# A four-stage graph network on one core: attention of the first stage turned once and masked by VectorE out of PSUM, with the periods of all engines laid out anew

## The diff under test

Stage a turns the masked attention once, without triangles. VectorE multiplies `expo_a` with the adjacency itself (128x128, row sum `edge_sum`), takes the diagonal of that with the identity, and makes `den_a` from one operation instead of two. TensorE turns one 128x128 block. VectorE, instead of ScalarE, reads it out of PSUM, twice through a broadcast, and multiplies it with the two triangles into `attn_ta`; since a turned upper triangle is a lower one, the product takes its halves in swapped order. ScalarE's copy, GpSimd's masks and their tiles go. The tables `ORDER`, `FIRST` and `SPLITS` are written anew for all engines.

```diff
 ORDER = {
-    "pe": "xcxxyybayyyayyyxcbxwbwccwwcwccwcaccdacayyyyyyyyawcbwxxxxcxxxcwbcxcxwccbccabwcwyybaxxxx",
+    "pe": "ccbwcwyybaxxxxcxxyyyyyayyyaxcbxxcwbcbwcwwccwccacwacadyyyyyyyyawcbwxxxxcxxxcwbwxccxabcc",
...
-                    for i in range(2):
-                        mm = nc.tensor.transpose(a1[:, 128 * i:128 * (i + 1)], attn_a[:, i, :], ident[:, :])
-                    mm.then_inc(ata_done[g], 1)
+                    nc.tensor.transpose(a1[:, 0:128], attn_a[:, :], ident[:, :]).then_inc(ata_done[g], 1)
                     yield
                     pe.wait_ge(*attn_ta_ready.at(g, k))
-                    product(a1[:, 0:D], [(attn_ta[:, i, :], sides[:, i, :]) for i in range(2)]).then_inc(ctx_a_done[g], 1)
+                    product(a1[:, 0:D], [(attn_ta[:, 1 - i, :], sides[:, i, :]) for i in range(2)]).then_inc(ctx_a_done[g], 1)
...
-                    act.wait_ge(*ata_done.at(g, k))
-                    copy(attn_ta[:, :, :], chunked(a1[:, 0:256]), scale=1.0).then_inc(attn_ta_ready[g], 1)
-                    yield
...
                     if l == 0:
-                        dve.wait_ge(*masks_a_ready.at(g))
+                        dve.wait_ge(*adj_loaded.at(g))
                     dve.wait_ge(*expo_a_ready.at(g, k))
-                    V.scalar_tensor_tensor(attn_a[:, :, :], expo_a[:, :].unsqueeze(1).to_broadcast([128, 2, 128]), 1.0,
-                                           adj_ul[:, :, :], op0=ALU.mult, op1=ALU.mult, accum_out=ul_sum[:, :])\
-                        .then_inc(attn_a_ready[g], 1)
-                    yield
-                    V.scalar_tensor_tensor(junk_a[:, :], expo_a[:, :], 1.0, adj_d[:, :], op0=ALU.mult, op1=ALU.mult,
+                    V.scalar_tensor_tensor(attn_a[:, :], expo_a[:, :], 1.0, adj_in[g % 4][:, :], op0=ALU.mult, op1=ALU.mult,
+                                           accum_out=edge_sum[:, :]).then_inc(attn_a_ready[g], 1)
+                    yield
+                    dve.wait_ge(*attn_a_ready.at(g, k))
+                    V.scalar_tensor_tensor(junk_a[:, :], attn_a[:, :], 1.0, ident[:, :], op0=ALU.mult, op1=ALU.mult,
                                            accum_out=d_sum[:, :]).then_inc(d_sum_ready[g], 1)
                     yield
-                    dve.wait_ge(*attn_a_ready.at(g, k))
-                    V.scalar_tensor_tensor(den0[:, :], z_sum[:, :], 1e-10, ul_sum[:, :], op0=ALU.mult, op1=ALU.add)\
-                        .then_inc(den0_ready[g], 1)
-                    dve.wait_ge(*d_sum_ready.at(g, k))
-                    dve.wait_ge(*den0_ready.at(g, k))
-                    V.tensor_tensor(den_a[:, :], den0[:, :], d_sum[:, :], ALU.add).then_inc(den_a_ready[g], 1)
+                    V.scalar_tensor_tensor(den_a[:, :], z_sum[:, :], 1e-10, edge_sum[:, :], op0=ALU.mult, op1=ALU.add)\
+                        .then_inc(den_a_ready[g], 1)
+                    yield
+                    dve.wait_ge(*ata_done.at(g, k))
+                    V.tensor_tensor(attn_ta[:, :, :], a1[:, 0:128].unsqueeze(1).to_broadcast([128, 2, 128]), upper_lower[:, :, :],
+                                    ALU.mult).then_inc(attn_ta_ready[g], 1)
                     yield
...
-            def mask_a(g):
-                pool.wait_ge(*adj_loaded.at(g))
-                if g:
-                    pool.wait_ge(*d_sum_ready.at(g - 1, 2))
-                P.tensor_tensor(adj_ul[:, 0, :], adj_in[g % 4][:, :], upper_lower[:, 0, :], ALU.mult)
-                P.tensor_tensor(adj_ul[:, 1, :], adj_in[g % 4][:, :], upper_lower[:, 1, :], ALU.mult)
-                P.tensor_tensor(adj_d[:, :], adj_in[g % 4][:, :], ident[:, :], ALU.mult).then_inc(masks_a_ready[g], 1)
-                yield
```

More of the change, by code:

```diff
@@ L19 @@
 ORDER = {
-    "pe": "xcxxyybayyyayyyxcbxwbwccwwcwccwcaccdacayyyyyyyyawcbwxxxxcxxxcwbcxcxwccbccabwcwyybaxxxx",
[L21 to L24, removed]
+    "pe": "ccbwcwyybaxxxxcxxyyyyyayyyaxcbxxcwbcbwcwwccwccacwacadyyyyyyyyawcbwxxxxcxxxcwbwxccxabcc",
+    "act": "bwbcacccbbacbcxbpcpcpwpwwccaccabcbcbwbppccbwppxbp",
+    "dve": "aaacancaccbcbcbbaccpbabcbbpbpjpjaajajpjaaacaamaiaiqicipaincncbcacczccazcbpbpbnbppzaapbbbpb"
+           "abppappbpaaaca",
+    "pool": "aqbcanbmba",
 }
 FIRST = {
[4 rows of a table removed]
[4 rows of a table added]
 }
 SPLITS = {
[L34 to L37, removed]
+    "act": [(0, 36), (0, 43), (1, 1), (1, 1), (1, 4), (1, 21), (1, 23), (1, 24),
+            (1, 27), (1, 27), (1, 30), (1, 33), (1, 37), (1, 37), (1, 43), (1, 47)],
+    "dve": [(1, 82), (1, 94), (1, 99), (2, 1), (2, 2), (2, 21), (2, 21), (2, 35),
+            (2, 45), (2, 49), (2, 57), (2, 69), (2, 69), (2, 72), (2, 82), (2, 86)],
 }
@@ L79, in gnn_stack_kernel @@
         hta_hi, hta_lo = sb("hta_hi", [128, CHUNKS, 128], f16), sb("hta_lo", [128, CHUNKS, 128], f16)
-        adj_ul, adj_d = sb("adj_ul", [128, 2, 128]), sb("adj_d", [128, 128])
-        expo_a, attn_a, junk_a = sb("expo_a", [128, 128]), sb("attn_a", [128, 2, 128]), sb("junk_a", [128, 128])
+        expo_a, attn_a, junk_a = sb("expo_a", [128, 128]), sb("attn_a", [128, 128]), sb("junk_a", [128, 128])
         attn_ta = sb("attn_ta", [128, 2, 128])
@@ L84, in gnn_stack_kernel @@
         self_part, ctx_a, scaled_a, affine_a = (sb(n, [128, D]) for n in ("self_part", "ctx_a", "scaled_a", "affine_a"))
-        row_max, neg_max, z_sum, ul_sum, d_sum, den0, den_a, r_den_a, diag_a = (
-            sb(n, [128, 1]) for n in ("row_max", "neg_max", "z_sum", "ul_sum", "d_sum", "den0", "den_a", "r_den_a",
+        row_max, neg_max, z_sum, edge_sum, d_sum, den_a, r_den_a, diag_a = (
+            sb(n, [128, 1]) for n in ("row_max", "neg_max", "z_sum", "edge_sum", "d_sum", "den_a", "r_den_a",
                                       "diag_a"))
@@ L158, in gnn_stack_kernel @@
         hta_hi_ready, hta_lo_ready = Signal("hta_hi_ready", 2), Signal("hta_lo_ready", 2)
-        masks_a_ready = Signal("masks_a_ready")
         ua_done, row_max_ready, neg_max_ready = Signal("ua_done", 2), Signal("row_max_ready", 2), Signal("neg_max_ready", 2)
         expo_a_ready, attn_a_ready, d_sum_ready = Signal("expo_a_ready", 2), Signal("attn_a_ready", 2), Signal("d_sum_ready", 2)
-        den0_ready, den_a_ready = Signal("den0_ready", 2), Signal("den_a_ready", 2)
+        den_a_ready = Signal("den_a_ready", 2)
         r_den_a_ready, diag_ready = Signal("r_den_a_ready", 2), Signal("diag_ready", 2)
@@ L696, in chain_a @@
                     V.reciprocal(r_den_a[:, :], den_a[:, :]).then_inc(r_den_a_ready[g], 1)
+                    yield
+                    dve.wait_ge(*d_sum_ready.at(g, k))
                     dve.wait_ge(*r_den_a_ready.at(g, k))
@@ L1005, in stream @@
                     yield from steps(g)
-            woven("pool", n=stream(start_a), l=stream(mask_a), a=stream(roots_a), m=stream(mask_b), b=stream(roots_b),
+            woven("pool", n=stream(start_a), a=stream(roots_a), m=stream(mask_b), b=stream(roots_b),
                   q=stream(mask_c), c=stream(roots_c))
```

## What the kernel has to compute

```python
u = einsum('bid,bjd->bij', h, h) / sqrt(D)
a = softmax(u, axis=-1)
delta = a * adjacency
attn = delta / (sum(delta, axis=-1, keepdims=True) + 1e-10)
hl, hs, hr = h @ wl.T + b_l, h @ ws.T + b_s, h @ wr.T + b_r
ctx = (attn * upper) @ hl + diagonal(attn)[..., None] * hs + (attn * lower) @ hr
h = relu(layernorm(ctx) * g + beta)
```

## Baseline

| | us |
|---|---|
| median of three runs | 3185.84 (3185.23 to 3186.56) |
| the profiled execution | 3186.09 |
| its span, first to last instruction | 3184.3 |
| PE busy | 3094.4 (97%) |
| DVE busy | 2685.0 (84%) |
| ACT busy | 1670.1 (52%) |
| POOL busy | 522.6 (16%) |

### Its profile

The page is one execution under the profiler, slowest core; times in us unless marked ns, Lnnn a source line. Parts: engine busy times, 40 slices in busy tenths (PEclk is TensorE's granted clock), DMA queues, the critical chain, the costliest instruction groups (busy, mean ns, idle before and its releaser), DMA issues.

```text
span 3184.3 us, 86264 instructions
## 1 busy us (share of the span) xinstructions
PE 3094.4 (97%) x34944; PEld 2411.7 (76%) x34944; DVE 2685.0 (84%) x7641; ACT 1670.1 (52%) x4437; POOL 522.6 (16%) x908
## 2 busy tenths in 40 slices
PE   4999999999999999999999999999999999999996
PEld 2777777777777777777777777777777777777774
DVE  5888888888888888888888888888888888888885
ACT  4455555555555555555555555555555555555553
POOL 1111111111111111111111111111111111111110
PEclk8999999999999999999999999999999999999997
DMA  5000000000000000000000000000000000000000
GB/s 172 11 8 13 9 11 13 8 13 13 8 13 13 7 13 14 7 13 13 8 13 13 7 13 13 7 13 10 11 13 8 13 13 8 13 13 8 13 7 6
DMA packets 37030, 47.73 MB, mean 15 GB/s; under 512 B 3679, under 2 KB 36635, under 8 KB 36635
## 3 DMA queue, kind: packets, MB, share of 16 engines
q1 hardware_dynamic: 30544, 33.31, 3.3%
q10 hardware_dynamic: 6090, 8.91, 0.9%
HBM read 29.59 MB, written 12.58 MB: 13 GB/s over the span
## 4 chain that ended last, share of the span: by engine, by line
PE 95%; ACT 2%; DVE 1%; issue 1%; POOL 0%; ACTq 0%; POOLq 0%
PE bank_a L270 27%; PE bank_c L270 23%; PE bank_b L270 20%; PE bank_c L314 7%; PE bank_b L301 4%; PE bank_c L444 4%; PE bank_b L308 2%; PE bank_b L314 2%; PE bank_c L460 1%; PE bank_c L461 1%; PE bank_c L459 1%; PE bank_a L347 1%; ACT htc_hi L565 1%; PE bank_b L397 1%; PE bank_a L314 1%
## 5 line engine op out<-in xcount | busy, mean ns | idle before, releaser
L579 ACT ACTIVATE prob<-score,neg_head_max 128x128 f32<-128x128 f32 x1536 | 489.0, 393 | 31.3 <-DVE neg_head_max L839 30.6
L270 PE MATMUL bank_c<-htc_hi,w_hi 128*128 128x128 f16 x2304 | 409.4, 219 | 0.0
L270 PE MATMUL bank_c<-htc_lo,w_hi 128*128 128x128 f16 x2304 | 409.3, 219 | 0.0
L270 PE MATMUL bank_c<-htc_hi,w_lo 128*128 128x128 f16 x2304 | 409.2, 219 | 0.0
L270 PE MATMUL bank_a<-w_hi,hta_hi 128*128 128x384 f16 x1152 | 377.4, 328 | 0.0
L270 PE MATMUL bank_a<-w_lo,hta_hi 128*128 128x384 f16 x1152 | 377.2, 328 | 0.0
L834 DVE SCALAR_TENSOR_TENSOR score<-bank_c,bias 128x384 f32<-128x384 f32 x512 | 280.0, 547 | 81.0 <-PE bank_c L444 80.8
L839 DVE TENSOR_REDUCE neg_head_max<-score 128x3 f32<-128x384 f32 x512 | 279.7, 546 | 8.9
L632 DVE SCALAR_TENSOR_TENSOR pt_lo<-bank_c,pt_hi 128x384 f16<-128x384 f32 x512 | 269.8, 545 | 2.2 <-ACT pt_hi L503 2.0
L936 POOL TENSOR_TENSOR rstd_b<-mean_var_b,plus_half 128x1 f32<-128x1 f32 x128 | 71.1, 555 | 1211.7 <-DVE mean_var_b L641 1211.7
L314 PE MATMUL bank_c<-ident,prob 128*128 128x128 f32 x1536 | 245.8, 276 | 9.5 <-ACT prob L579 9.3
(11 more groups left out here) (179 smaller groups left out, 8935.2 us busy)
## 6 DMA issues: line engine op xcount, KB each, us to landing
x_in<-x SPq DMA_DIRECT2D x64, 192.0 KB, 2.4
out<-y_out SPq DMA_DIRECT2D x64, 192.0 KB, 2.3
w_stage<-w_t ACTq DMA_DIRECT2D x8, 576.0 KB, 3.9
adj_in<-adj SPq DMA_DIRECT2D x64, 64.0 KB, 2.2
score<-w_t ACTq DMA_DIRECT2D x4, 576.0 KB, 3.8
prob<-w_t ACTq DMA_DIRECT2D x3, 576.0 KB, 4.0
norms<-norm_rows SPq DMA_DIRECT2D x8, 192.0 KB, 6.9
w_stage<-w_t SPq DMA_DIRECT2D x2, 576.0 KB, 5.4
```

The lines of the kernel that those rows point to most:

```text
L270: mm = nc.tensor.matmul(out_ap, a, b, start=first and i == 0, stop=last and i == len(pairs_of) - 1)
L579: ex = nc.scalar.activation(prob[:, j, c, :], score[:, j, c, :], ACT.Exp, bias=neg_head_max[:, j, c:c + 1])
```

## On the chip

Change in run time: -0.46%.

The changed kernel takes 3170.94 us (median of five runs, 3170.66 to 3171.57; the profiled execution 3170.94, its span 3169.2). Against the kernel before the ratio is 0.9954, with a 95% interval of 0.9943 to 0.9966: 14.9 us faster, where the forecast's sum was 12.2.

The account below looks back on a forecast made before the run. TensorE's own instruction time was taken as the price of a period. Terms -16.6 - 10.1 + 12.6 + 1.9 + 0 gave -12.2 us on 3186.09, hence 3173.6 us, range 3158 to 3192.

Parts of the forecast that it names:

- The transposes: TensorE, stage a: one turn of attn_a fewer per layer saves 0.16 and 0.10 us, 16.6 us over 64 graphs.
- The turn of adj: TensorE: moved behind the turns of node_c and node_a, it fills the wait for htc_hi; 10.1 us saved.
- The wait for attn_tb: TensorE, second layer: product of lin with attn_tb waits 0.2 us after attn_b's turn and ScalarE's copy; 12.6 us lost.
- The queue behind it: VectorE from attn_tb's stats to the last pt_lo against TensorE's work there: both 5.44 us; 0.03 us taken, 1.9 lost.
- affine_b: VectorE operation beside GpSimd's masks: 721 ns should fall near node_b's 609 once they go, returning up to 0.1 us.
- VectorE's load: Masked PSUM read adds at most 0.58 us a period, hidden by 6.7 us idle: 0; if uncovered, 37 us lost.
- the dearer read: PSUM read of 424 ns on VectorE against 384 on ScalarE; if on the path, 5 us lost.
- node_c: TensorE's 0.14 us wait for VectorE's node_c ahead of its turn stays: 0, ends -9 and +22 us.

Follow-up runs that it names:

- run 6: Changed kernel with the second transpose of attn_a put back in both layers, into columns that nothing reads: 3183.83 us, 12.9 us slower than the changed kernel.
- run 1: Kernel before with only the turn of adj moved behind the turns of node_c and node_a: 3185.68 us, ratio 1.0001 to the kernel before.
- run 8: Changed kernel with the turn of adj back ahead of the product of attn_ta and the sides: 3175.89 us, 5.0 us slower than the changed kernel.
- run 9: Changed kernel with both first turns of prob between attn_b's turn and its second-layer product, and VectorE reordered to ready attn_b earlier: 3162.76 us.
- run 12: Kernel before with adj's turn behind those of node_c and node_a, and GpSimd's masks moved away from affine_b: 3184.30 us, ratio 0.9994 to the kernel before.
- run 7: Changed kernel with GpSimd's three mask products kept as dead work beside affine_b: 3177.28 us, 6.3 us slower than the changed kernel.
- run 2: Changed kernel's new work with the kernel before's ORDER, FIRST and SPLITS, only new steps being placed: 3192.12 us, ratio 1.0022 to the kernel before.
- run 5: Changed kernel plus one dead 128x128 VectorE operation per graph behind the second-layer diagonal sum of stage a: 3171.09 us, the same as the changed kernel.
- run 3: Changed kernel with the second-layer product of lin and attn_tb behind the next half product, its VectorE stats moved back too: 3192.31 us.

## Review

### Why the prediction came out as it did

*The transposes, -16.6.* Right in kind, 13.2 by the rows and 12.9 by run 6. The pair in the first layer costs 0.22, less than the 0.26 taken, but the product of lin with attn_tb behind the short products with v takes 0.73 where 0.65 stood behind the turn of attn_a, so this layer saves 0.10 and not 0.16. The turn of attn_b in the second layer, which was no term of the sum, gave 0.06 more, 3.6 us.

*The turn of adj, -10.1.* This step failed in its size and in its argument. It went into the shadow of htc_hi as foretold, but where it had stood it was no loss: it lay in the 0.89 us from the turn of attn_a to the product. Moved alone it gave 0 (run 1), in the new order it is worth 5 (run 8).

*The wait for attn_tb, +12.6.* It came as worked out: 0.64 us from turn to product against 0.71, TensorE's work 0.44 against 0.49, the wait 0.20. That the product behind the wait takes 0.75 instead of 0.72, 1.9 us, was no term. Closing the wait, with attn_b made ready earlier, gave back 8 us (run 9).

*The queue behind it, +1.9, and affine_b.* No wait for pt_lo was left in the periods (1.9 us in four places of the whole run), so 0. affine_b fell to the 610 ns that the node_b row had promised, and run 7 shows its worth in the new order, 6 us. The rule of the Trainium skill ("Perfetto Trace Analysis", Optimizing Scalar/DVE Operations) that GpSimd and VectorE share a port agrees: 700 ns with the masks beside it, 609 with the masks elsewhere.

*VectorE's load, 0.* The masked read takes 412 ns, 28 more than ScalarE's copy of the same size, and the loss that was feared from the dearer read does not show: from the turn to the product it is 0.86 us with it (run 2) and 0.89 with the copy. What VectorE's time costs goes by the place: 0.20 us more cost nothing in one (run 5), and 0.09 cost 0.09 in another (run 7). "6.7 us idle in a period" was no measure of either.

*node_c, 0 with an end of -9.* The step that missed most. Of the 0.14 us that were read as a wait for node_c behind the product with the sides, 0.10 are the price of that product's own late operand: where attn_ta is late, its load isn't ahead of it and it takes 0.10 longer (1.39 for 1.29, in runs 1 and 12 too, where it starts 0.06 after the copy). With half a product in that latency both this 0.10 and about as much of the step ahead went, 0.20 us or some 12 us in all. In the kernel before node_c ended only 0.08 ahead of its turn (1548.08 and 1548.16), so that trace alone allowed either reading; run 12, with 0.17, does not.

*Not foreseen:* the product of m_sides and htb_full stands right behind the scores of stage c and takes 1.40 instead of 1.30, 6.5 us. By the rows -13.2 (transposes) - 3.6 (attn_b) - 5 (adj) - 12.6 (latency of attn_ta) + 12.6 + 1.9 (attn_tb) + 6.5 is -13.4; with 0.9 from the ramp and 0.5 from the drain it is -14.8, and the two profiled executions differ by 15.15.

So that the sum was close is luck, since its errors offset: the transposes gave 3 less, adj's 10 was half unreal, the queue's 1.9 did not come and 8 of losses at two products were missing, while the shorter latency ahead of the sides, some 12, and the 3.6 of attn_b were not in it. What stays open: why the load does not run ahead of a product behind the scores was not tried, nor whether the old order with only the half product moved would have given the 12 us; the rows say so, no run does.

### What to carry to other kernels

A step's own time on the busiest engine is gained only if it isn't lying in a latency (turn, copy out of PSUM, product) that something else must fill; look for the product whose weight load starts together with it, even where the waits view books nothing. Fill such a latency with work that is ready, and then ask what stands behind the product on the other engine: run 3 closed the wait and lost 21 us, run 9 closed it and won 8. An engine's idle time counts by its place in the chain, not by the period.

### What the runs showed of the hardware

What an f32 product costs TensorE goes, in these traces, with how far its first weight load starts ahead of it, whatever the reason. The product of lin with attn_tb takes 0.65 us with 0.11 (run 9) or 0.16 (run 3) ahead, 0.72 with 0.03 (second layer before), 0.73 with 0.02 (first layer after, behind the short products with v) and 0.75 with nothing ahead, where it waits for attn_tb. The product with the sides takes 1.29 with 0.11 or more ahead and 1.39 with nothing; that of m_sides and htb_full takes 1.30 with 0.16 ahead and 1.40 with nothing, where m_sides was ready and the scores stood ahead. The Trainium skill ("TensorE: Matmul & The Clock Gate", Architectural detail: the array is 16× 32×32, not 1× 128×128) says that TensorE's queue may pull weight loads ahead of matmuls in flight; these rows agree, and show the price where it doesn't.

A transpose of 128x128 goes the same way: 0.11 us with its load 0.07 or more ahead (attn_b in the changed kernel), 0.14 with 0.02 (behind the short products with v) and 0.17 with nothing (attn_b behind the scores, before). The prediction's terms for the turns and for node_c were of that size.
